# Codeword requests ahead of the corner requests of the second tile half, in the scoring stage

**Profile.** The page is one execution under the profiler, slowest core; times in us unless marked ns, Lnnn a source line. Parts: engine busy times, 40 slices in busy tenths (PEclk is TensorE's granted clock), DMA queues, the critical chain, the costliest instruction groups (busy, mean ns, idle before and its releaser), DMA issues.

```text
span 1796.4 us, 41875 instructions
## 1 busy us (share of the span) xinstructions
PE 1571.3 (87%) x15564; PEld 1294.5 (72%) x15564; DVE 1501.9 (84%) x2927; ACT 1105.4 (62%) x1547; POOL 1220.5 (68%) x1437
## 2 busy tenths in 40 slices
PE   4686689899998989889899899989998898988998
PEld 3545666688667876588667796678865797668998
DVE  5486589888998988878798788988899778987998
ACT  2021666477655866467665686648765676658996
POOL 6143467767778667685677867776777866778774
PEclk9898799999999999989998999999999999999999
DMA  7476965697768975599656997679776895335653
GB/s 163 118 174 133 212 193 165 178 238 215 195 177 199 237 207 162 158 225 209 195 161 166 242 218 196 172 191 240 221 194 165 211 224 166 84 90 162 164 155 86
DMA packets 280768, 326.09 MB, mean 182 GB/s; under 512 B 205572, under 2 KB 219924, under 8 KB 276720
## 3 DMA queue, kind: packets, MB, share of 16 engines
q1 hardware_dynamic: 235768, 226.01, 47.9%
q0 software_dynamic: 37040, 82.95, 19.7%
q10 hardware_dynamic: 7760, 14.45, 2.5%
HBM read 253.50 MB, written 56.40 MB: 173 GB/s over the span
## 4 chain that ended last, share of the span: by engine, by line
PE 38%; DVE 19%; DMA 13%; issue 8%; DVEq 7%; POOL 7%; SPq 5%; ACT 2%; ACTq 1%; POOLq 0%
PE bank L1444 22%; DMA words<-in_codebook,code 7%; DVE code L1311 5%; DVEq L1310 4%; POOL fetched L665 3%; PE bank L1526 3%; PE bank L1558 3%; POOL words L712 3%; SPq L472 2%; PE bank L1575 2%; DMA y_patches<-yc 2%; DVE strip L1078 2%; DVE samp L1098 2%; PE bank L1424 2%; DMA arena<-xp 1%
## 5 line engine op out<-in xcount | busy, mean ns | idle before, releaser
L665 POOL DMA_INDIRECT fetched<-row_pairs,corner x768 | 735.5, 958 | 360.6 <-issue 198.0
L1444 PE MATMUL bank<-lent,tent 128*128 128x160 f32 x6144 | 935.8, 307 | 16.9 <-ACT lent L845 11.6
L1444 PEld LDWEIGHTS bank<-lent,tent 128*128 128x128 f32 x6144 | 870.5, 195 | 104.0 <-issue 71.0
L831 ACT ACTIVATE tent<-lent,row_at_sb 128x768 f32<-128x768 f32 x512 | 448.9, 924 | 56.0 <-PE bank L1444 38.9
L835 ACT ACTIVATE tent<-tent 128x1536 f32<-128x1536 f32 x256 | 379.9, 1484 | 20.9 <-issue 0.4
L1078 DVE TENSOR_TENSOR strip<-bank,near 128x480 f32<-128x480 f32 x512 | 331.1, 648 | 67.2 <-PE bank L1444 61.1
L712 POOL DMA_INDIRECT words<-in_codebook,code x256 | 246.4, 963 | 104.1 <-issue 56.4
L1575 PE MATMUL bank<-cb,xs 64*128 64x512 f32 x512 | 217.8, 643 | 14.8 <-DVE code L1311 7.7
L1098 DVE TENSOR_REDUCE samp<-strip 128x192 f32<-128x960 f32 x186 | 214.5, 1153 | 15.2
L912 ACT COPY xs<-xn 32x128 f32<-32x128 f32 x256 | 75.5, 295 | 221.3 <-PE bank L1575 203.2
L820 ACT COPY samp_t<-bank 96x384 f32<-96x384 f32 x256 | 119.4, 467 | 129.2 <-PE bank L1431 54.7
(11 more groups left out here) (159 smaller groups left out, 1430.3 us busy)
## 6 DMA issues: line engine op xcount, KB each, us to landing
lent<-z_rows SPq DMA_DIRECT2D x254, 384.0 KB
picked_weights<-arena SPq DMA_DIRECT2D x12, 1800.0 KB
arena<-picked_weights SPq DMA_DIRECT2D x21, 720.0 KB
arena<-windows SPq DMA_DIRECT2D x276, 50.0 KB, 3.5
fetched<-row_pairs,corner POOLq DMA_INDIRECT x768
arena<-xp SPq DMA_DIRECT2D x90, 136.0 KB
arena<-row_pairs SPq DMA_DIRECT2D x64, 160.0 KB
slice<-picked_weights SPq DMA_DIRECT2D x14, 720.0 KB
```

The lines of the kernel that those rows point to most:

```text
L665: pool.indirect_dma_start(fetched[:, N % FETCHES, k].rearrange("p q c -> p (q c)"), None, pairs_dram[b % 2], bass.IndirectOffsetOnAxis(ap= ...
L831: act.activation(w[:, piece], zs[:, N % SPREADS, :], ACT.Abs, bias=row_at[:, piece:piece + 1])
L1444: m = pe.matmul(STRIPS[j % 3][:, XW * C * e:XW * C * (e + 1)], tent[:, N % TENTS, c, DENSE * d + e], picture[:, b % 2, i, c], start=(c == ...
```

**Old kernel.**

| | before |
|---|---|
| median of three runs | 1796.74 us |
| the profiled execution | 1798.24 us |
| its span | 1796.4 us |
| mean granted TensorE clock | 0.954 |
| PE busy | 1571.3 us (87%) |
| DVE busy | 1501.9 us (84%) |
| ACT busy | 1105.4 us (62%) |
| POOL busy | 1220.5 us (68%) |
| corners, line 665, POOL | 768 requests, 735.5 us |
| codewords, line 712, POOL | 256 requests, 246.4 us |

**Computes.**

```
x = x + conv0(gn(x))   # patches of 8x8, each through the conv of one of 8 experts
x = x + conv1(gn(x))   # 3x3 conv, weights mixed per image from 4 experts
x = x + vq(gn(x))      # nearest of 512 codewords of 32 numbers, for each pixel
x = x + conv3(gn(x))   # 3x3 conv on samples at learned places

# vq
distances = sum(flat*flat, 1) + sum(codebook*codebook, 1) - 2*flat @ codebook.T
indices = argmin(distances, axis=1)
quantized = codebook[indices]

# conv3: nine samples for each pixel, each the weighted sum of four corners
out = tap(x0,y0)*.. + tap(x1,y0)*.. + tap(x0,y1)*.. + tap(x1,y1)*..
```

**Patch.** In GpSimd's program for the scoring stage the call that issues the strung halves of unit (t, i) moves from ahead of to behind the codeword requests. It matters for units with odd i alone, since only these have requests. Other engines' programs stay as they are.

```diff
                 for t in range(TILES):
                     for i in range(IMG):
-                        at("scores", *beside_score(t, i))
                         if i % 2 == 1:
                             look_up(g, t, i - 1)
                             look_up(g, t, i)
+                        at("scores", *beside_score(t, i))
                     if t == TILES // 2 - 1 and k and g > 0:
                         pick_weights(k, 1)
```

**Estimate beforehand.** It took GpSimd in the scoring stage as nearly without a gap, one request every 1.25 us. About 1.9 us in each of seven stages gave 13 us, 1796.7 + 13 = 1810; it predicted 1809 us, range 1797 to 1821.

**After the run.** New time over old: 1.011, so slower.

| | before | after |
|---|---|---|
| median of seven runs | 1796.74 us | 1816.4 us |
| the profiled execution | 1798.24 us | 1822.29 us |
| its span | 1796.4 us | 1820.4 us |
| mean granted TensorE clock in it | 0.954 | 0.946 |
| POOL busy | 1220.5 us | 1223.0 us |

The kernel became slower: the ratio of the times is 1.011, with a 95% interval of 1.0078 to 1.0142. The number of instructions and the bytes moved are the same in both traces.

What follows compares the result with a forecast made beforehand.

Steps and rivals of the forecast that it cites:

- the likeliest case: Whole kernel: slower, at a chance of 0.57, against 0.30 for within 0.5% and 0.13 for faster.
- The stage's start, 1.4 us later: GpSimd at the scoring stage's start: waiting for the second code, corners and sums end near 909.9, against 908.5 before.
- Tile 4, 2.2 us later: GpSimd at tile 4: held for a code ready at 946.26, its requests end at 951.3, against 949.1.
- Behind the gather of weights, 0.6 us: The big pick of weights starts later by part of 1.4 us; the words behind it come some 0.6 us later.
- Tile 6, 1.3 us: GpSimd at tile 6: code ready at 971.4, 13.75 us of requests behind it, the last ending at 985.1 against 983.8.
- Seven stages at 1.9 us: Scoring stages: about 1.9 us lost in each of seven, the first group having no corners; 13 us in sum.
- The gain that the change can have, judged small: Words of tile 1 are asked for 3.75 us earlier, but the wait behind the pick swallows that.
- The other side, 1786 us: Earlier codewords end TensorE's waits, 1.5 us in seven stages, and delayed corners are hidden: 1786 us; faster had chance 0.13.
- Little slack at the end: Stage's end: last codeword request starts at 982.59, VectorE's residual at 985.88 without idle time, so little slack is left.

**Why the prediction was right in direction, and where its sum was off.**

The measured 1816.4 us lies in the range of 1797 to 1821, and slower was the likeliest case, but 1809 was 7 us too low, and the sum reached its 13 us by terms of which several were wrong.

In what follows, a code is the place of the nearest codeword that VectorE finds, words are what GpSimd then asks for with it, and corners are what it asks for on behalf of the previous group's sampled conv. A scoring stage works through tiles 0 to 7 and is timed from the norm ahead of it to its second residual, and the times in it count from that norm.

The main cause of the outcome: GpSimd is one queue of requests, 1.25 us apart, and the change makes it stand still for VectorE's codes with corners behind the wait that it could have asked for. This costs in two of six moved places, tile 0 (the first pair of codes) and tile 6, and it costs most in the stages where a large gather of weights stands ahead of tile 4's words. At tile 6 the change ties the last request of the stage to the code: in all 18 stages with that gather and the new order in tile 6 (the whole change, tile 6 alone, and tiles 0 and 6) it starts 13.1 us behind the end of the code, so every microsecond by which the code is late reaches it. With the old order there the distance is 11.2 us or more. With the new order in tiles 0 and 6 alone the kernel took 1814.94 us, a ratio of 1.011, as the whole change; with it in the other four places 1791.12 us, a ratio of 0.9981. The six scoring stages with the second gather of weights took 20.7 us more in sum, and the scoring stage of the last group, which has no such gather, took 86.74 us and not 86.94.

Point by point:

- **The stage's start, 1.4 us later: right.** The first codes are waited for with corners and sums undone. In all traces with the new order in the first pair, the second gather of weights is asked for at 45.7 to 46.0 us after the norm, and at 44.0 to 44.6 us with the old order. It follows from what GpSimd lost: it started corners 3.4 us after the norm and now starts them 7.6 us after, with only two codeword requests (2.5 us) done in between.
- **Tile 4, 2.2 us later: a line misread.** The forecast held GpSimd at tile 4 for a code that is ready at 946.26 us. That is the code of tile 4's second pair (946.26 is on the clock of the trace, where this stage's norm is at 897.22). The moved request needs that of the first pair, which is ready at 941.58 us, before GpSimd comes for it. With the new order in tiles 1, 2, 4 and 5, GpSimd goes on at tile 4 with no gap, and the six stages take 87.1 us against 88.1. The term was not added into the 13 us, so the error cost nothing.
- **Behind the gather of weights, 0.6 us: too small.** The sum took "part of the 1.4 us", but the gather came later by all of it (45.7 and not 44.3 us). The last code of tile 6 came on average 1.9 us later (74.3 and not 72.4 us after the norm); with the first pair alone in the new order 1.7 us. How the gather holds the words is seen from the run that made it small: tile 4's words are then turned at 61.2 us with no wait for a transfer, and not at 63.3 us behind one. The Trainium skill says of this, in "DMA: Bandwidth & Descriptors", section "Queues, rings and completion order", where it describes transfers issued by SyncE and ScalarE, that the increment of a transfer's semaphore is a write that lands only after every earlier write of the same DMA engine. The trace shows the same picture for gathers issued by GpSimd: words asked for at 950.34 us of the trace, behind a large gather asked for at 941.52, were on the chain for 10.60 us, where the requests of tiles 3 and 7, the only ones whose landing is recorded, take 2.5 us in the median. In all 36 stages with the large gather, six in each of the six traces that have it, tile 4's words are turned 1.5 to 2.3 us after that gather has landed. Whether the words themselves or only their count came late is not told apart by this.
- **Tile 6, 1.3 us: about right, but for a reason that needs the gather.** With the new order there alone the last request came 1.2 us later and the stages took 1.9 us more, and what adds the other 0.7 us between that request and the residual was not taken apart. The forecast had this cost in seven stages. It exists in those six where VectorE comes late to tile 6: in the last group the code is there at 70.6 us, and GpSimd asked with it at 74.6 us before, behind the corners, and at 70.9 us after, ahead of them, with the same last request (83.7 us). With the gather made small the new order opened no gap at tile 6, and the cost of the change fell from 3.5 to 1.0 us a stage.
- **Seven stages at 1.9 us: wrong in both factors.** The runs show six at 3.5 us: 1.9 us until tile 6's code, 1.1 us from there to the last request, and 0.5 us from it to the residual. The failed step is "in each of seven stages" together with the 0.6 us. The two errors partly cancelled, which is luck: 13 us forecast against 20.7 us in the stages and 19.7 us in the median. The forecast's own sum gives 1810, from which its 1809 differs by 1 us without a reason.
- **The gain that the change can have, judged small: right.** Words of tile 1 are asked for earlier, and TensorE's wait for them shrank from about 0.9 us to 0.5 us in a stage. The wait behind the gather stands after it. The other side, 1786 us, did not occur.
- **"Little slack at the end": half right.** It was read from one stage, in which VectorE reached its residual without waiting. That held in three of eight groups before; in the other five it already waited. After the change it waits in all eight, 21.0 us and not 12.3 in sum.

Two things stay open. The new order in tile 0 alone gave 14 us in its profiled execution, of which 5.6 us lie in the six stages; the rest lies outside them, at a granted clock of 0.946, and no run says why. And tile 4's turn moved by only 1.0 us on average where tile 6's code moved by 1.9. Single stages of the kernel before differ by 4.6 us in that turn (61.8 to 66.5 us), since their large gathers took from 15.4 to 19.9 us to land, and why the gathers differ so is not known.

**What to carry to other kernels.**

On an engine that issues requests in program order and is nearly full, put the work whose inputs are ready ahead of the work that must wait, and look at where the awaited engine is late: an order that costs nothing where codes are ready can open a gap of 4 us behind another engine's wait. Look also for a large transfer asked for ahead of a small one: here words took 10.60 us behind a gather of weights, and moving the gather by 1.4 us moved what follows. Count the stages that have all the parts of a mechanism before multiplying; the one stage without the large gather did not change at all.

**What was not expected.**

The same reordering was worth -1.0, +0.9 and +1.9 us a stage in three sets of tiles of one loop: tiles 1, 2, 4 and 5, tile 0 alone, and tile 6 alone. With tiles 0 and 6 together it was worth 3.5 us, more than 0.9 and 1.9. The timelines give a reason: with tile 0 alone the code of tile 6 comes 1.7 us later, but GpSimd comes for it later still, and its idle time ahead of tile 7 (1.81 us in the stage of group 4) takes up part of its lateness. The new order in tile 6 makes the last request follow the code and uses up just that idle time. That the costs do not add is not shown by the times, however. Each stage mean is from one trace whose stages scatter by several us, and the ratios of the whole kernel go the other way within their intervals: 1.0079 and 1.0058 alone, 1.011 together.
